# Reordering router, shared-expert and row-load work between the last attention head and the first routed block

### What is the reference?

```python
logits = x @ gate_weight.T                       # 8 experts
scores = softmax(logits)
topk_w, topk_idx = top_k(scores, 2)
topk_w = topk_w / (sum(topk_w) + 1e-20)
cw = zeros((T, E)).at[arange(T)[:, None], topk_idx].add(topk_w)
g = silu(einsum('th,efh->tef', x, w_gate)) * einsum('th,efh->tef', x, w_up)      # F = 176
y = einsum('te,teh->th', cw, einsum('tef,ehf->teh', g, w_down))
y = y + (silu(x @ sw_gate.T) * (x @ sw_up.T)) @ sw_down.T                        # FS = 352
...
x = x + tanh(g_ffn[1]) * y
```

### What was edited?

New numbers in `AFTER_HEADS` and `SHARED` put the engines' events between the last head and the blocks in another order, the row loads' groups hold 1, 1, 2, 3, 6 and 10 blocks instead of 1, 2, 4, 5, 5 and 6, and TensorE reads the three words with the experts' numbers before the fifth shared tile's down product instead of after it. The order on TensorE from the first shared transpose on (the digit is the tile) was T0, down0, router transposes, gate2, router products, up2, T1, down1, ranks, gate3, up3, T2, down2, gate4, up4, T3, down3, T4, down4; it is T0, router transposes, down0, router products, T1, gate2, down1, ranks, up2, gate3, T2, up3, down2, gate4, T3, up4, down3, T4, words, down4.

```diff
-XB_GROUPS = [1, 2, 4, 5, 5, 6]
+XB_GROUPS = [1, 1, 2, 3, 6, 10]
...
 AFTER_HEADS = {
-    "z_stat": 1.0, "z_xn": 3.0, "z_T": 5.0, "z_table": 4.5, "z_route": 7.0, "z_pick": 8.0, "z_mask": 9.5, "z_rank": 11.5, "z_pos": 13.0, "z_blocks": 14.0,
-    "z_weight": 12.0, "z_scatter": 14.0,
+    "z_stat": 1.0, "z_xn": 3.0, "z_T": 4.9, "z_table": 4.5, "z_route": 7.0, "z_pick": 8.0, "z_mask": 9.5, "z_rank": 10.6, "z_pos": 12.0, "z_blocks": 13.0,
+    "z_weight": 10.0, "z_scatter": 12.5, "z_words": 21.5,
 }
...
 SHARED = {
-    "s_gate": [-17, 0.2, 6.0, 13.0, 17.5],
-    "s_up": [-12, 0.3, 8.0, 13.5, 17.6],
-    "s_silu": [-3, 1.5, 9.0, 14.5, 19],
-    "s_mul": [2.0, 3.5, 11, 17.2, 20],
-    "s_T": [2.8, 9.3, 16.0, 19.5, 21.0],
-    "s_hid": [3.0, 9.5, 16.1, 19.7, 21.2],
-    "s_down": [3.5, 10.0, 16.5, 20.0, 22.0],
-    "s_out": [4.8, 11.2, 18.0, 21.0, 23.0],
+    "s_gate": [-17, 0.2, 7.8, 12.8, 17.4],
+    "s_up": [-12, 0.3, 11.5, 14.6, 18.8],
+    "s_silu": [-3, 1.5, 9.0, 13.5, 18.0],
+    "s_mul": [2.0, 3.5, 12.3, 15.2, 19.4],
+    "s_T": [2.8, 7.5, 13.9, 18.2, 21.0],
+    "s_hid": [3.0, 7.9, 14.2, 18.5, 21.2],
+    "s_down": [6.0, 9.0, 16.0, 20.0, 22.5],
+    "s_out": [6.5, 11.0, 17.0, 21.0, 23.0],
 }
...
+            words, expert = [], {}
+
+            def z_words(_):
+                pe.wait_ge(s["blocks_ready"], 2)
+                words.extend(pe.value_load(blocks[0:1, j:j + 1], min_val=0, max_val=2 ** 24 - 1) for j in range(3))
...
             in_order("pe", mine)
-            pe.wait_ge(s["blocks_ready"], 2)
-            words = [pe.value_load(blocks[0:1, j:j + 1], min_val=0, max_val=2 ** 24 - 1) for j in range(3)]
-            expert = {}
             pe.wait_ge(s["wsplit"], WCHUNKS)
             pe.wait_ge(s["wsplitL"], WCHUNKS)
```

More of the change, by code:

```diff
@@ L880, in b_down @@
                        for c in range(2)]).then_inc(s["down_done"], 1)
-            mine = dict(chunk=chunk, B=B_proj, C=C_proj, broadcast=broadcast, nsum=nsum, yT=yT, c_lnT=c_lnT, piece=piece, scores=scores, piece_T=piece_T, probs_T=probs_T, project_out=project_out, values=values,
+            words, expert = [], {}
+            def z_words(_):
+                pe.wait_ge(s["blocks_ready"], 2)
+                words.extend(pe.value_load(blocks[0:1, j:j + 1], min_val=0, max_val=2 ** 24 - 1) for j in range(3))
+            mine = dict(chunk=chunk, B=B_proj, z_words=z_words, C=C_proj, broadcast=broadcast, nsum=nsum, yT=yT, c_lnT=c_lnT, piece=piece, scores=scores, piece_T=piece_T, probs_T=probs_T, project_out=project_out, values=values,
                         f_xqT=f_xqT, f_up=f_up, f_hT=f_hT, f_down=f_down, G=value_out, a_lnT=a_lnT, m_T=m_T, m_route=m_route,
```

### Where does the old version spend its time?

How to read it: one execution, slowest core, us unless ns; L and a number is a source line. 1 busy time by engine, 2 the same in 40 slices (tenths; PEclk the granted TensorE clock), 3 DMA queues, 4 the chain that set the end, 5 groups by cost and what they waited for, 6 DMA issues and landing times.

```text
span 663.0 us, 9745 instructions
## 1 busy us (share of the span) xinstructions
PE 566.6 (85%) x2736; PEld 425.0 (64%) x2736; DVE 488.3 (74%) x1070; ACT 370.3 (56%) x830; POOL 434.9 (66%) x424
## 2 busy tenths in 40 slices
PE   4787787975697588999998979989999999879995
PEld 3443443632354467777777767878887886659984
DVE  4678779887998668786898787897668773644544
ACT  2976877568264284447743448644454458425651
POOL 1077768778486787667766967768877788533450
PEclk9988988977899798999999999999999999999999
DMA  8696001100001000000000000024000040025215
GB/s 304 272 358 215 0 0 65 64 0 0 1 0 33 0 1 0 1 1 0 1 1 1 25 9 1 0 86 151 17 1 1 6 138 2 1 89 161 81 65 198
DMA packets 13227, 39.00 MB, mean 59 GB/s; under 512 B 2768, under 2 KB 9296, under 8 KB 11576
## 3 DMA queue, kind: packets, MB, share of 16 engines
q1 hardware_dynamic: 11160, 33.12, 14.8%
q0 software_dynamic: 1872, 5.13, 2.2%
q10 hardware_dynamic: 144, 0.13, 0.1%
HBM read 32.20 MB, written 15.56 MB: 72 GB/s over the span
## 4 chain that ended last, share of the span: by engine, by line
PE 39%; DVE 17%; issue 6%; ACT 3%; POOL 2%; SPq 1%; DMA 1%; DVEq 0%; ACTq 0%; POOLq 0%
PE ps L503 12%; PE ps L721 6%; PE ps L746 5%; PE ps L757 5%; DVE hs L1516 3%; PE ps L709 2%; PE ps L733 2%; PE ps L793 2%; DVE rr L1488 1%; ACT work L1105 1%; DVE stage L1508 1%; DVE hs L1521 1%; PE ps L835 1%; DVE work L1532 1%; DVE st L1256 1%
## 5 line engine op out<-in xcount | busy, mean ns | idle before, releaser
L1105 ACT ACTIVATE work<-ps,hs,rq 128x256 f32<-128x256 f32 x128 | 71.1, 560 | 105.2 <-DVE hs L1521 105.2
L1731 POOL TENSOR_TENSOR work<-work,bcz 128x512 f32<-128x512 f32 x64 | 81.9, 1290 | 21.9 <-DVE work L1347 21.8
L576 PE MATMUL ps<-work,nwin 128*128 128x512 f32 x128 | 73.6, 660 | 9.8 <-DVE stage L1353 7.1
L1776 POOL TENSOR_TENSOR work<-work 128x512 f32<-128x512 f32 x60 | 62.4, 1040 | 28.2 <-ACT work L1098 27.8
L1516 DVE TENSOR_REDUCE hs<-ps 128x2 f32<-128x512 f32 x64 | 44.0, 688 | 42.6 <-PE ps L721 42.5
L757 PE MATMUL ps<-G,work 128*128 128x256 f32 x256 | 67.8, 388 | 3.8 <-DVE work L1532 3.4
L1098 ACT COPY work<-ps 128x512 f32<-128x512 f32 x64 | 37.7, 590 | 59.3 <-PE ps L503 59.2
L1796 POOL TENSOR_TENSOR work<-work,hs 128x512 f32<-128x512 f32 x64 | 66.7, 1042 | 1.3 <-DVE hs L1526 1.3
L746 PE MATMUL ps<-work,ctxn 128*128 128x256 f32 x256 | 67.0, 384 | 0.0
L721 PE MATMUL ps<-stage 128*128 128x256 f32 x256 | 65.9, 380 | 0.4 <-DVE work L1347 0.4
L503 PE MATMUL ps<-rA,xT 128*128 128x512 f32 x192 | 56.1, 428 | 9.5 <-DVE x L1446 3.2
(11 more groups left out here) (276 smaller groups left out, 1433.5 us busy)
## 6 DMA issues: line engine op xcount, KB each, us to landing
slots<-in_fill SPq DMA_DIRECT2D x8, 1032.0 KB, 18.4
eraw<-in_gu SPq DMA_DIRECT2D x1, 2816.0 KB
stage<-in_w SPq DMA_DIRECT2D x2, 1024.0 KB, 9.4
G<-in_Wo SPq DMA_DIRECT2D x1, 2048.0 KB, 12.5
eraw<-by_slot SPq DMA_DIRECT2D x4, 512.0 KB, 5.1
G<-slots SPq DMA_DIRECT2D x13, 129.0 KB, 2.1
work<-slots SPq DMA_DIRECT2D x10, 129.0 KB, 2.1
sraw<-in_sh SPq DMA_DIRECT2D x1, 1088.0 KB
```

Of the source, the lines that this page charges most:

```text
L576: pe.matmul(ps[:, Y_BANK, :], nwin[:, P - CH - CH * jj:2 * P - CH - CH * jj], hC[n % HC], start=(jj == 0), stop=(jj == JT - 1)).then_inc(s ...
L1105: act.activation(Pb[n % 4][:, qt, :], ps[:, n % 2, qt * S:qt * S + S], ACT.Exp, bias=hs[:, n % 4, 2 + qt:3 + qt], scale=rq[:, (n // GRP) % ...
L1731: pool.tensor_tensor(hC[n % HC], hb[n % HB], Cs[hf], ALU.mult).then_inc(s["hc_done"], 1)
L1776: pool.tensor_tensor(psq[p % 2], praw[p % 4], praw[p % 4], ALU.mult).then_inc(s["psq_done"], 1)
```

### How long did it take before?

| | |
|---|---|
| median of 3 runs | 662.93 us (662.05 to 663.04) |
| the profiled execution's own time | 664.85 us |
| its span | 663.0 us |
| PE busy | 566.6 us (85%) |
| DVE busy | 488.3 us (74%) |
| POOL busy | 434.9 us (66%) |
| ACT busy | 370.3 us (56%) |

### What happened to the run time?

| | before | after |
|---|---|---|
| median of 8 runs each | 663.01 us (662.05 to 664.75) | 660.76 us (659.26 to 661.08) |
| span of the profiled execution | 663.0 us | 659.2 us |

The account below looks back on a forecast made before the run. TensorE has almost no gap in the routed blocks, so how early they start, set by the chain before them, was taken to count; 2.3 + 1.5 = 3.8 us less gave 659.2 us, range 657.6 to 661.8.

Parts of the forecast that it names:

- The router chain: Between last head and first routed block: two waits of 1.2 us removed, less 0.1, so places come 2.3 us earlier than 579.37.
- The first row transpose: On TensorE at the first routed block: start near 589.1 us instead of 591.41, 2.3 us earlier.
- The fourth transpose: On TensorE, with blocks 2 and 3 grouped: no more 1.45 us wait for block 6's rows, counted as 1.5 us.
- The loads behind it: Last group's ten row loads, each issued about 1.1 us after the one before: land about 3 us ahead of need.
- way to slower: Last group of ten loads: if stores slowed them to 1.6 us each, block 13 waits some 8 us; time 667 us.
- The sum: Whole gain: 2.3 us at the first row transpose plus 1.5 us at the fourth, 3.8 us.

### Why was the prediction right, and where its steps missed?

The forecast was 659.2 us, 3.8 us less, within 657.6 to 661.8. The median was 660.76 us and the ratio says 2.2 to 3.8 us less: the direction and the range held, and the gain forecast is at the upper end of the interval. The profiled pair, whose executions reach the last residual sum of attention within 0.01 us of each other, differ by 3.88 us from there to the products behind the routed blocks.

The main cause is that TensorE, which works through the 23 routed blocks almost without a gap, starts on them earlier and isn't stopped for rows soon after. Its waits among the shared products ahead of the blocks add up to 3.25 us instead of 5.30, counted from that sum, and the transpose of the first block's rows starts 24.08 us after it instead of 26.88. The rows are there by then: the places are ready at 577.09 us instead of 579.37, the last scatter lands at 584.31 instead of 586.73, and the first block's rows land at 587.39 us, ahead of the transpose at 588.62; at their old time, 589.73 us, it would have had to wait. And the fourth block no longer waits for the loads of three blocks behind it. Together they bring the fourth block's transpose from 597.01 to 592.58 us. The new order with the old groups of loads shortened the stretch by 0.92 us, the new groups with the old order by 1.81 us, both together by 3.88 us. The two alone add up to less than both because the new order alone lost 1.56 us to a lower clock, around a wait of 1.75 us at the fourth block.

Point by point:

- **The router chain.** The prediction counted 1.2 us for a gate product that no longer runs ahead of the router products and 1.2 us for the ranks' wait behind a down product, less 0.1 us: 2.3 us. Measured 2.28 us, but not term by term. The router products started 1.27 us earlier, while the mask was ready only 0.89 us earlier (574.89 instead of 575.78), since one VectorE product in between took 0.56 us instead of 0.18; why is not shown. From mask to ranks 1.24 us became 0.06, and 0.21 us more came between ranks and places. So the total is in part luck. The down product still stands ahead of the ranks; it only no longer waits there for its input.
- **The first row transpose.** Predicted 2.3 us earlier, at 589.1 us; it came at 588.62 us, 2.8 us earlier. The step expected the block numbers, which VectorE now computes ahead of the third tile's product, to hold TensorE up; the timeline shows no idle time of TensorE there. With the later shared tiles put back into the old order and the router part kept, this transpose started 1.0 us later, and the stretch grew by 0.29 us only, since the wait at block 7, counted from 0 (below), was gone; it was still 3.59 us shorter than before.
- **The fourth transpose.** Predicted 1.5 us for the wait that goes away; the new groups alone gave 1.81 us, of which 0.17 us is the slow pass behind a gap that went with it.
- **The loads behind it.** The prediction looked at block 13, counted from 0, the first of the group of ten. These loads landed at 612.87 us, 1.8 us ahead of the need at 614.63 and not about 3 us, and made nobody wait. Its way to slower, 8 us if the ten loads came 1.6 instead of 1.1 us apart, is added up wrongly: ten times 0.5 us less the 3 us ahead is 2 us. The sum had no term for block 7 and its group of six. That group landed at 601.56 us, while TensorE, at 2.12 us a block, was ready at 599.05 + 2.12 = 601.17 us. The wait and the slower pass behind it (2.43 us instead of 2.12) cost 0.74 us. With a first transpose at 589.1 us, as forecast, TensorE would have been ready at about 601.65 us, behind that landing. So the transpose that came early and the wait that was not foreseen belong together, and that 3.8 us were forecast and 3.88 us measured in the stretch is in part luck: 2.80 us to the first transpose, 1.64 us more to the fourth, 0.18 us for the slower pass that is gone, less 0.74 us. The wait itself is a near miss: in the two kernels that differ from the changed one only in the order of some shared products or in the place of the words' read, the group landed 37.31 and 36.56 us after the sum instead of 37.02, and nobody waited.
- **The timed gain is smaller than the sum.** The middle of the interval is 3.05 us, the stretch says 3.88 us. The work ahead of the change scatters by up to 2.8 us between profiled executions, so the difference of 0.8 us can't be placed by these runs; it stays open.

The row loads of 129 KB landed a median of 2.0 to 2.2 us after their issue. So a block that waits for a group of six pays the issue of all six loads, some 1.1 us each, and the last one's landing. The Trainium skill, DMA: Bandwidth & Descriptors, "Anatomy of one DMA — SWDGE (gpsimd) path", says that a transfer issued by GpSimd has a fixed cost of about 2.0 us whatever its size. The trace agrees for GpSimd's last scatter, which landed 2.52 us after its issue; the row loads, which SyncE issues, come close to the same figure.

### What carries over to other kernels?

When loads go out one by one and a semaphore covers a group, the first block of a group waits for the last load of it; compare the time of each such landing with the time at which the consumer is ready, group by group, not only for the largest. Bring the source forward and cut the early groups together: with the new order alone, which brings the rows 2.4 us earlier, TensorE still waited 1.75 us for the old group, lost 1.56 us to a lower clock and kept 0.92 us. Filling small gaps of an engine that will wait for data a little later buys little: 1.0 us of earlier start was worth 0.29 us. Put a read into an engine's registers where the engine still has queued work to run beside it (next section).

### What did the runs show of the hardware that was not expected?

With the new order and the old groups of loads TensorE stood still for 1.41, 0.72 and 1.75 us within some nine us, and its granted clock fell to 0.50, which is 1.2 GHz, though only 1.3 us after it had begun to work again; it came back some three us later. A matmul of 88 rows took 0.41 us in this time and 0.28 us after it, and 1.56 us were lost. Before the change a wait of 1.45 us at the same place, with waits of 0.62, 0.83 and 0.32 us ahead of it, left the clock at 1.00, and so did waits of 1.42 and 0.89 us after the change. The Trainium skill, TensorE: Matmul & The Clock Gate, "Part 1: The HAM clock gate", says that the clock is full or half depending on how busy the engine has been; the two levels in this trace agree.

Reading the three words into TensorE's registers took its queue some 2.2 us in all, but what TensorE lost by it ranged from nothing to 0.8 us. The reads in the changed kernel, and with the later shared tiles in the old order (count, shortest, median and longest in ns, first and last start in us):

```profile
L886 PEldq TENSOR_LOAD <-blocks x3: 306/311/494, 584.9 to 586.5; - x3
...
L886 PEldq TENSOR_LOAD <-blocks x3: 304/311/492, 583.9 to 585.4; - x3
```

In the changed kernel they began at 584.9 us, right after VectorE's product for the fifth tile (done at 584.83), which the transpose ahead of them in the program waits for, and were done at 587.1; TensorE had run out of work at 585.83, and its wait ahead of the fifth down product grew from 0.62 to 1.42 us. Read behind that product, they left 0.83 us ahead of the first row transpose before the change and 0.93 us with the new order. With the later tiles in the old order they ran from 583.9 to 586.1 us, while TensorE was busy with the fourth down product and the fifth transpose until 585.66, and the wait ahead of the fifth down product stayed at 0.62 us.
